# A graph layer with a mixture of experts: the first expert layer computed transposed, its weights fetched per token tile

## The chip, the core and the metric

The kernel runs on one core of a Trainium2 chip. The metric is device time in microseconds, the median of the runs; lower is better.

## The reference

Two graph convolutions with batch norm come first and are not touched. Then every one of 6,250 tokens of width 256 goes through the two of 16 experts that its gate picks:

```python
def _L0_ffn_ref(x, gate_w, gate_b, w1, b1, w2, b2, gamma, beta):
    gate_logits = x @ gate_w + gate_b                    # 16 experts
    topk_vals, topk_idx = jax.lax.top_k(gate_logits, 2)
    topk_w = jax.nn.softmax(topk_vals, axis=-1)
    h = jax.nn.relu(jnp.einsum('bsh,ehf->bsef', x, w1) + b1)      # 256 -> 512
    expert_out = jnp.einsum('bsef,efh->bseh', h, w2) + b2         # 512 -> 256
    sel = jnp.take_along_axis(expert_out, topk_idx[:, :, :, None], axis=2)
    moe = jnp.sum(topk_w[..., None] * sel, axis=2)
    y = x + moe
    ...                                                  # layer norm of y
x = x + _L0_gnn_ref(_layernorm(x), ...)                  # two graph convolutions
x = x + _L0_ffn_ref(_layernorm(x), ...)
```

## The kernel before

The gate part takes 25 blocks of up to two tiles of 128 tokens, normalizes them, multiplies by the gate weights and stores the tokens in DRAM; meanwhile all first-layer weights (8 MB) are loaded into SBUF. The route part picks two experts for each token and sorts the token copies into 114 tiles of 128 slots, each tile for one expert; three quarters of the second-layer weights are loaded there. The expert part runs the tiles in a software pipeline: GpSimd gathers the tokens of tile t, TensorE transposes them, multiplies by the first weights of the tile's expert, transposes the hidden values, and multiplies by the second weights; ScalarE and VectorE copy between, and GpSimd adds the results to sums in DRAM by a scatter. In each round TensorE takes, in this order, the input transposes of tile t, the hidden transposes of t-2, the first layer of t-1 and the second layer of t-2. All values are float32; a float32 product is two passes in the trace, a transpose is one.

Of the kernel before, what the change touches and what calls it, by code (L numbers as in the profile page):

```python
# [23 lines left out]
F32 = mybir.dt.float32  # L24
# [5 lines left out]
ALU = mybir.AluOpType  # L30
# [29 lines left out]
MT = -(-(2 * N + (P - 1) * NE) // P)  # L60
# [1116 lines left out]
def gate_stage(nc, m, x, gate_w, gate_b, beta, ew1):  # L1177
    RING = 3
    with ExitStack() as ctx:
# [28 lines left out]
        with nc.Block() as block:  # L1208
# [47 lines left out]
            @block.scalar  # L1256
            def _(act):
                def normalize(b):
                    n = tiles_of(b)
                    act.wait_ge(s_zt[b % 4], 16 * (b // 4 + 1))  # L1260
                    wait(act, s_zb, b - RING + 1)
                    for c in range(2):
                        last = act.activation(zn[b % RING][:, 0:n, c, :], zt[b % 4][:, 0:n, c, :], ACT.Identity, bias=m.offset[:, c:c + 1],
                                              scale=m.scale[:, c:c + 1])
                    last.then_inc(s_zn, 1)

                def spread(b):
                    if tiles_of(b) == 2:
                        r = b % RING
                        act.wait_ge(s_shift, b + 1)  # L1270
                        wait(act, s_xt, b - RING + 1)
                        wait(act, s_kept[r], 16 * (b // RING))
                        act.activation(xn[r][:, 1, :], x1[r][:, 1, :], ACT.Identity, bias=back_by[b % 2][:],
                                       scale=rstd[b % 2][:, 1:2]).then_inc(s_xna, 1)

                def copy(b):
                    n = tiles_of(b)
                    act.wait_ge(s_xt, b + 1)
                    wait(act, s_g, b - 1)
                    act.activation(xnT[b % 2][:, 0:n, :], xps[b % 2][:, 0:n * D].rearrange("p (t n) -> p t n", t=n), ACT.Copy).then_inc(s_xc, 1)  # L1280

                normalize(0)
                normalize(1)
                for k in range(2):
                    act.dma_start(m.ew1[:, k, :, :], ew1[:, k * P:(k + 1) * P, :].rearrange("e p f -> p e f")).then_inc(m.s_weights, 16)
                for b in range(NB + 2):
                    if b >= 2:
                        copy(b - 2)
                    if b + 2 < NB:
                        normalize(b + 2)  # L1290
                    if 1 <= b <= NB:
                        spread(b - 1)
                    if b < NB:
                        act.wait_ge(s_mv, b + 1)
                        wait(act, s_rstd, b - 1)
                        act.activation(root[b % 2][:], mv[b % RING][:, :, 1], ACT.Sqrt, bias=m.eps[:, 0:1]).then_inc(s_root, 1)
# [93 lines left out]
def route_stage(nc, m, eb1, ew2):  # L1390
# [7 lines left out]
    with ExitStack() as ctx:  # L1398
# [20 lines left out]
        done = sb("done", [P, MT // 2, NE], BF16)  # L1419
# [30 lines left out]
        with nc.Block() as block:  # L1450
            @block.sync
            def _(sp):
                sp.dma_start(m.acc[0:NPAD, :], m.rows[0:NPAD, 0:D]).then_inc(s_init, 16)
                sp.dma_start(rows1[:], eb1.rearrange("e (c p) -> (e c) p", p=P)).then_inc(s_b1, 16)
                for k in range(3):
                    sp.dma_start(m.ew2[k][:], ew2[:, k * P:(k + 1) * P, :].rearrange("e p f -> p e f")).then_inc(m.s_weights2, 16)
                sp.wait_ge(s_extra, 2)
                sp.dma_start(m.rows[:, D:RW].rearrange("(t p) d -> p t d", p=P), extras[:]).then_inc(s_exin, 16)
                sp.wait_ge(s_exin, 16)
                sp.wait_ge(s_init, 16)  # L1460
                sp.wait_ge(m.s_weights, 32)
# [30 lines left out]
            def _(dve):  # L1492
# [68 lines left out]
                for v in range(2):  # L1561
                    half = slice(v * (MT // 2), (v + 1) * (MT // 2))
                    step(dve.tensor_tensor(done[0:1], end[x][0:1, :].unsqueeze(1).to_broadcast([1, MT // 2, NE]),
                                           tile_f[:, half].unsqueeze(2).to_broadcast([1, MT // 2, NE]), ALU.is_le))
                    step(dve.reduce_sum(exp_f[:, half], done[0:1], AX.X))
# [78 lines left out]
def expert_stage(nc, m, ew2, eb2):  # L1644
    XE, YE = 2, 3
    with ExitStack() as ctx:
# [5 lines left out]
        def ps(name):  # L1652
# [3 lines left out]
        hid, hT = sb("hid", [P, FF], 1)[0], sb("hidT", [P, 4, P], 1)[0]  # L1656
        wsel = sb("token_weight", [P, 1], 4)
        b2 = sb("bias2_rows", [P, NE, D], 1)[0]
        xps, hps, tps, yps = ps("xe_ps"), ps("hid_ps"), ps("hidT_ps"), ps("ye_ps")
        s_in, s_sum = [sem(f"xe_in{i}") for i in range(XE)], [sem(f"ye_summed{i}") for i in range(YE)]  # L1660
        s_xt, s_xc, s_h, s_hid, s_ht, s_hc, s_y, s_yb, s_yc, s_ws, s_w2, s_b2 = (sem(n) for n in (
            "xe_transposed", "xeT_copied", "hid_ready", "hid_copied", "hid_transposed", "hidT_copied", "ye_ready", "ye_bias_ready", "ye_copied",
            "token_weight_ready", "expert_weights2_in", "bias2_in"))

        with nc.Block() as block:
            @block.sync
            def _(sp):
                sp.wait_ge(s_in[1], 16)
                sp.dma_start(m.ew2[3][:], ew2[:, 3 * P:4 * P, :].rearrange("e p f -> p e f")).then_inc(s_w2, 16)
                sp.wait_ge(s_w2, 16)  # L1670
                sp.wait_ge(m.s_weights2, 48)

            @block.gpsimd
            def _(pool):
# [6 lines left out]
                gather(0)  # L1681
                for t in range(MT + 3):
                    if t + 1 < MT:
                        gather(t + 1)
# [9 lines left out]
            def _(pe):  # L1694
                for t in range(MT + 2):
                    if t < MT:
                        pe.wait_ge(s_in[t % XE], 16 * (t // XE + 1))
                        wait(pe, s_xc, t - 1)
                        for c in range(2):
                            last = pe.transpose(xps[t % 2][:, c * P:(c + 1) * P], xe[t % XE][:, c * P:(c + 1) * P], m.ident[:])  # L1700
                        last.then_inc(s_xt, 1)
                    if 0 <= t - 2 < MT:
                        a = t - 2
                        pe.wait_ge(s_hid, a + 1)
                        wait(pe, s_hc, a - 1)
                        for c in range(4):
                            last = pe.transpose(tps[a % 2][:, c * P:(c + 1) * P], hid[:, c * P:(c + 1) * P], m.ident[:])  # L1707
                        last.then_inc(s_ht, 1)
                    if 0 <= t - 1 < MT:
                        a = t - 1  # L1710
                        if a == 0:
                            pe.wait_ge(m.s_weights, 32)
                        e = pe.value_load(m.expert[0:1, a:a + 1], min_val=0, max_val=NE - 1)
                        pe.wait_ge(s_xc, a + 1)
                        wait(pe, s_hid, a - 1)
                        for k in range(2):
                            last = pe.matmul(hps[a % 2][:], xT[a % 2][:, k, :], m.ew1[:, k, bass.ds(e, 1), :].rearrange("p o f -> p (o f)"),  # L1717
                                             start=(k == 0), stop=(k == 1))
                        last.then_inc(s_h, 1)
                    if 0 <= t - 2 < MT:  # L1720
                        a = t - 2
                        if a == 0:
                            pe.wait_ge(m.s_weights2, 48)
                            pe.wait_ge(s_w2, 16)
                        e = pe.value_load(m.expert[0:1, a:a + 1], min_val=0, max_val=NE - 1)
                        pe.wait_ge(s_hc, a + 1)
                        wait(pe, s_yc, a - 1)
                        for k in range(4):
                            last = pe.matmul(yps[a % 2][:, 0:D], hT[:, k, :], m.ew2[k][:, bass.ds(e, 1), :].rearrange("p o f -> p (o f)"),  # L1729
# [4 lines left out]
            def _(act):  # L1734
                act.dma_start(b2[:].rearrange("p e n -> p (e n)"),
                              eb2.rearrange("e n -> (e n)").rearrange("(a n) -> a n", a=1).to_broadcast([P, NE * D])).then_inc(s_b2, 16)
                for t in range(MT + 2):
                    if t < MT:
                        act.wait_ge(s_xt, t + 1)
                        wait(act, s_h, t - 1)  # L1740
# [9 lines left out]
                    if 1 <= t <= MT:  # L1750
                        a = t - 1
                        act.wait_ge(s_h, a + 1)
                        wait(act, s_ht, a)
                        act.activation(hid[:], hps[a % 2][:], ACT.Copy).then_inc(s_hid, 1)  # L1754

            @block.vector
            def _(dve):
                for t in range(MT + 3):
                    if 0 <= t - 2 < MT:
                        e = dve.value_load(m.expert[0:1, t - 2:t - 1], min_val=0, max_val=NE - 1)  # L1760
# [6 lines left out]
                    if 0 <= t - 2 < MT:  # L1767
                        a = t - 2
                        dve.wait_ge(s_ht, a + 1)
                        wait(dve, s_y, a)  # L1770
                        for c in range(4):
                            last = dve.tensor_scalar(hT[:, c, :], tps[a % 2][:, c * P:(c + 1) * P], m.b1t[:, bass.ds(e * 4 + c, 1)], 0.0,  # L1772
                                                     ALU.add, ALU.max)
                        last.then_inc(s_hc, 1)
                    if t < MT:
# [4 lines left out]
                                                 in1=xe[t % XE][:, D:D + 1], op0=ALU.mult, op1=ALU.add).then_inc(s_ws, 1)  # L1780

# [110 lines left out]
def program(nc, x, src, dst, w0, b0, g0, bt0, w1, b1, g1, bt1, gate_w, gate_b, ew1, eb1, ew2, eb2, gamma, beta, out):  # L1892
# [12 lines left out]
    m.s_weights, m.s_weights2 = nc.alloc_semaphore("expert_weights_in"), nc.alloc_semaphore("expert_weights2_in_early")  # L1905
    with ExitStack() as ctx:
# [43 lines left out]
        with ExitStack() as big:  # L1950
# [3 lines left out]
            m.ew1 = big_sb("ew1", [P, 2, NE, FF], F32)  # L1954
            m.b1t = big_sb("b1_columns", [P, NE * FF // P], F32)
            gate_stage(nc, m, x, gate_w, gate_b, beta, ew1)
            m.sem.renew()
            m.ew2 = [big_sb(f"ew2_{k}", [P, NE, D], F32) for k in range(3)]
            route_stage(nc, m, eb1, ew2)
            routing.close()  # L1960
            m.ew2.append(big_sb("ew2_3", [P, NE, D], F32))
            m.sem.renew()
            expert_stage(nc, m, ew2, eb2)
# [23 lines left out]
```

## Time and profile before

| what | value |
|---|---|
| median of 3 runs | 2334.76 us (2332.41 to 2334.98) |
| profiled execution, span | 2334.8 us |
| TensorE busy | 2008.8 us, 86% |
| VectorE, ScalarE, GpSimd busy | 1205.3, 1076.2, 479.4 us |
| gate part | about 1567 to 1671 us of the span |
| ScalarE's queue issues the second 4 MB of first weights | 1570.96, for 8.50 us |
| route part | about 1671 to 1766 us |
| expert part | about 1766 to 2240 us |
| TensorE busy in 1900 to 2100 | 200.0 of 200 us, at full granted clock |

The profiled execution's own time is its span; the table's stretches are read from the timeline. Busy times of different engines overlap.

### The profile page before, as it was taken

The numbers are of one execution on the slowest core, as the hardware profiler recorded it, in microseconds if no ns is written. First come the engines' busy times: TensorE is split into PE (matmuls) and PEld (weight loads), VectorE is DVE, ScalarE is ACT, GpSimd is POOL, SyncE is SP. The second block draws the span as 40 slices with busy tenths as digits, with TensorE's granted clock in tenths as the row PEclk, the third lists the DMA queues.
The fourth block names the chain that finished last, engine by engine and source line by source line (L and its number), as shares of the span: only waits on it lengthen the run. The fifth ranks groups of instructions, "written<-read, shape, count | busy, mean of one in ns | idle before, by whom it ended". The sixth has DMA issues, their size and how long they took to land. (4 is left out here: it accounts for less than half of the span.)

```text
span 2334.8 us, 38181 instructions
## 1 busy us (share of the span) xinstructions
PE 2008.8 (86%) x11502; PEld 1553.6 (67%) x11502; DVE 1205.3 (52%) x2929; ACT 1076.2 (46%) x1754; POOL 479.4 (21%) x411
## 2 busy tenths in 40 slices
PE   1689999999999998799999999965527999999950
PEld 1467777777777776678888888854425666666630
DVE  6676777676777774622222222224473444444448
ACT  0357777777777775722223222214412333333324
POOL 5650000000000000000000000003323666666634
PEclk9989999999999999899999999987858999999985
DMA  3332111111111111422222222218583444444458
GB/s 97 82 126 85 64 62 64 55 59 62 64 64 50 64 62 67 128 94 88 85 80 80 80 80 83 86 50 293 166 204 106 65 64 66 66 66 64 65 112 254
DMA packets 135580, 213.39 MB, mean 91 GB/s; under 512 B 19551, under 2 KB 112093, under 8 KB 135349
## 3 DMA queue, kind: packets, MB, share of 16 engines
q1 hardware_dynamic: 105980, 160.25, 21.1%
q0 software_dynamic: 25056, 40.61, 9.9%
q10 hardware_dynamic: 4440, 11.31, 1.4%
q8 instruction: 46, 0.75, 0.1%
q14 instruction: 58, 0.47, 0.1%
HBM read 124.33 MB, written 94.22 MB: 94 GB/s over the span
## 5 line engine op out<-in xcount | busy, mean ns | idle before, releaser
L683 PE MATMUL sum_ps_b<-h,counts 128*128 128x512 f32 x2401 | 654.1, 408 | 0.0
L1166 PE MATMUL sum_ps_p<-h,wide 128*128 128x512 f32 x2401 | 559.2, 393 | 8.6 <-DVE wide L1100 8.6
L1166 PEld LDWEIGHTS sum_ps_p<-h,wide 128*128 128x128 f32 x2401 | 448.8, 189 | 100.9 <-DVE wide L1100 9.0
L683 PEld LDWEIGHTS sum_ps_b<-h,counts 128*128 128x128 f32 x2401 | 423.8, 189 | 71.9
L706 ACT ACTIVATE counts<-group_ps 128x784 fp32r<-128x784 f32 x392 | 323.9, 826 | 202.2 <-PE group_ps L674 202.1
L1248 POOL MEMSET gate_w_sb<- 128x256 f32 x1 | 0.3, 307 | 1405.2 <-POOLq L332 1405.2
L636 DVE TENSOR_TENSOR lo_onehot<-iota,loT 128x1024 bf16<-128x1024 f16 x392 | 267.5, 682 | 0.0
L674 PEld LDWEIGHTS group_ps<-key_onehot,lo_onehot 128*128 128x128 bf16 x3136 | 177.0, 116 | 101.0 <-issue 83.4
L674 PE MATMUL group_ps<-key_onehot,lo_onehot 128*128 128x98 bf16 x3136 | 227.6, 215 | 5.8 <-DVE lo_onehot L636 5.8
L1729 PEld LDWEIGHTS ye_ps<-ew,hidT 128*128 128x128 f32 x912 | 168.6, 190 | 78.5 <-issue 60.8
L630 DVE TENSOR_TENSOR key_onehot<-key_table,keyT 128x784 bf16<-128x784 f16 x392 | 218.0, 556 | 3.3 <-PE group_ps L674 2.3
L1717 PE MATMUL hid_ps<-ew,xeT 128*128 x456 | 218.1, 601 | 0.1
L1729 PE MATMUL ye_ps<-ew,hidT 128*128 x912 | 215.5, 379 | 1.4 <-DVE hidT L1772 1.4
L714 ACT ACTIVATE count_bytes<-counts 128x768 uint8<-128x768 f32 (+1 forms) x245 | 209.9, 858 | 0.0
L1688 POOL DMA_INDIRECT moe_sums<-ye,slot_target x114 | 182.0, 1596 | 132.7 <-DVE ye L1765 132.7
L540 DVE SCALAR_TENSOR_TENSOR z_p<-sum_ps_p,dis,low_p 128x256 f32<-128x256 f32 x49 | 23.7, 484 | 343.2 <-ACT low_p L534 343.2
L534 ACT ACTIVATE low_p<-sum_ps_p,dis 128x256 f32<-128x256 f32 x49 | 23.3, 475 | 341.4 <-PE sum_ps_p L1166 341.4
L1765 DVE SCALAR_TENSOR_TENSOR ye<-ye_ps,token_weight,ye 128x256 f32<-128x256 f32 x114 | 55.1, 483 | 239.2 <-PE ye_ps L1729 239.2
L1772 DVE TENSOR_SCALAR hidT<-hidT_ps,b_columns 128x128 f32<-128x128 f32 x456 | 128.4, 344 | 40.1 <-PE hidT_ps L1707 40.0
L1678 POOL DMA_INDIRECT xe<-token_rows,slot_source x114 | 112.5, 987 | 119.2 <-POOLq L332 60.3
L1741 ACT ACTIVATE xeT<-xe_ps 128x256 f32<-128x256 f32 x114 | 43.8, 384 | 166.6 <-PE xe_ps L1700 166.6
L1754 ACT ACTIVATE hid<-hid_ps 128x512 f32<-128x512 f32 x114 | 68.1, 597 | 113.3 <-PE hid_ps L1717 113.3
(244 smaller groups left out, 2063.1 us busy)
## 6 DMA issues: line engine op xcount, KB each, us to landing
counts<-count_bytes SPq DMA_DIRECT2D x49, 784.0 KB, 3.3
bytes_in<-counts SPq DMA_DIRECT2D x49, 784.0 KB, 4.4
y_parts<-moe_sums SPq DMA_DIRECT2D x48, 256.0 KB, 3.5
ew<-in_L_ffn_w ACTq DMA_DIRECT2D x2, 4096.0 KB, 30.2
ew<-in_L_ffn_w SPq DMA_DIRECT2D x4, 2048.0 KB, 17.6
moe_sums<-zero_row POOLq DMA_DIRECT2D x1, 6784.0 KB, 22.6
z_t<-zt_b SPq DMA_DIRECT2D x49, 128.0 KB, 1.7
zt_in<-z_t SPq DMA_DIRECT2D x49, 128.0 KB, 2.2
```

Of the source, the lines that this page charges most:

```text
L630: dve.tensor_tensor(out[:], m.iota2[:].unsqueeze(1).to_broadcast([P, 4, KEYS, 2]), column.rearrange("p (g c) -> p g c", g=4).unsqueeze(2). ...
L636: dve.tensor_tensor(out[:], m.iota4[:].unsqueeze(1).to_broadcast([P, 2, P, 4]), column.rearrange("p (g c) -> p g c", g=2).unsqueeze(2).to_ ...
L674: last = pe.matmul(group_ps[q % RING][:, 4 * g + c, 0:KEYS], lo1[q % AHEAD][:, g, :, c], key1[q % AHEAD][:, 2 * g + c // 2, :, c % 2], sta ...
L683: last = pe.matmul(s.sum_ps[1 - r][:], counts[1 - r][:, h, :], m.h[:, h, :, :].rearrange("p a d -> p (a d)"), start=(h == 0), stop=(h == N ...
L706: act.activation(counts[r][:, :, q * 16:(q + 1) * 16].rearrange("p h (v d) -> p h v d", d=BD), group_ps[q % RING][:, :, 0:KEYS].rearrange( ...
L714: act.activation(bytes_[1 - r][:, first:end, :], counts[1 - r][:, first:end, :].bitcast(F32), ACT.Copy).then_inc(s_byte, 1)
L1166: last = pe.matmul(s.sum_ps[r][:], counts[r][:, h, :], m.h[:, h, :, :].rearrange("p a d -> p (a d)"), start=(h == 0), stop=(h == NT - 1))
L1678: pool.indirect_dma_start(out=xe[t % XE][:], out_offset=None, in_=m.rows, in_offset=bass.IndirectOffsetOnAxis(ap=m.source[:, t:t + 1], axi ...
L1688: pool.indirect_dma_start(out=m.acc, out_offset=bass.IndirectOffsetOnAxis(ap=m.target[:, a:a + 1], axis=0), in_=ye[a % YE][:], in_offset=N ...
L1717: last = pe.matmul(hps[a % 2][:], xT[a % 2][:, k, :], m.ew1[:, k, bass.ds(e, 1), :].rearrange("p o f -> p (o f)"), start=(k == 0), stop=(k ...
L1729: last = pe.matmul(yps[a % 2][:, 0:D], hT[:, k, :], m.ew2[k][:, bass.ds(e, 1), :].rearrange("p o f -> p (o f)"), start=(k == 0), stop=(k = ...
L1772: last = dve.tensor_scalar(hT[:, c, :], tps[a % 2][:, c * P:(c + 1) * P], m.b1t[:, bass.ds(e * 4 + c, 1)], 0.0, ALU.add, ALU.max)
```

## The change

The first layer is computed with the weights as the stationary operand and the transposed tokens as the moving one, so its result is already transposed. VectorE adds the bias and clamps the lower half of it and ScalarE the upper half. The first weights no longer stay in SBUF: SyncE fetches the 512 KB of each tile's expert into a ring of three. The token and result rings have four buffers. The last quarter of the second weights is loaded in the route part. The count of tiles is 113.

```diff
-MT = -(-(2 * N + (P - 1) * NE) // P)
+MT = (2 * N + (P - 1) * NE) // P
 ... gate_stage
-                for k in range(2):
-                    act.dma_start(m.ew1[:, k, :, :], ew1[:, k * P:(k + 1) * P, :].rearrange("e p f -> p e f")).then_inc(m.s_weights, 16)
 ... route_stage
-                for k in range(3):
+                for k in range(4):
                     sp.dma_start(m.ew2[k][:], ew2[:, k * P:(k + 1) * P, :].rearrange("e p f -> p e f")).then_inc(m.s_weights2, 16)
-                sp.wait_ge(m.s_weights, 32)
 ... expert_stage
-    XE, YE = 2, 3
+    XE, YE, WE = 4, 4, 3
-        hid, hT = sb("hid", [P, FF], 1)[0], sb("hidT", [P, 4, P], 1)[0]
+        hT = sb("hidT", [P, 4, P], 2)
+        w1 = sb("ew1_now", [P, 2, FF], WE)
 ... SyncE
-                sp.wait_ge(s_in[1], 16)
-                sp.dma_start(m.ew2[3][:], ew2[:, 3 * P:4 * P, :].rearrange("e p f -> p e f")).then_inc(s_w2, 16)
+                for t in range(MT):
+                    e = sp.value_load(m.expert[0:1, t:t + 1], min_val=0, max_val=NE - 1)
+                    wait(sp, s_h1, t - WE + 1)
+                    sp.dma_start(w1[t % WE][:].rearrange("p k f -> p (k f)"),
+                                 ew1[bass.ds(e, 1), :, :].rearrange("o (p k) f -> p (o k f)", k=2)).then_inc(s_w1[t % WE], 16)
 ... TensorE
-                            last = pe.transpose(xps[t % 2][:, c * P:(c + 1) * P], xe[t % XE][:, c * P:(c + 1) * P], m.ident[:])
+                            last = pe.transpose(xps[t % 2][:, c * P:(c + 1) * P], xe[t % XE][:, c:D:2], m.ident[:])
-                        pe.wait_ge(s_hid, a + 1)
-                        for c in range(4):
-                            last = pe.transpose(tps[a % 2][:, c * P:(c + 1) * P], hid[:, c * P:(c + 1) * P], m.ident[:])
-                        for k in range(2):
-                            last = pe.matmul(hps[a % 2][:], xT[a % 2][:, k, :], m.ew1[:, k, bass.ds(e, 1), :].rearrange("p o f -> p (o f)"),
-                                             start=(k == 0), stop=(k == 1))
+                        pe.wait_ge(s_w1[a % WE], 16 * (a // WE + 1))
+                        for c in range(4):
+                            half = (hps0 if c < 2 else hps1)[a % 2]
+                            for k in range(2):
+                                last = pe.matmul(half[:, (c % 2) * P:(c % 2 + 1) * P], w1[a % WE][:, k, c * P:(c + 1) * P], xT[a % 2][:, k, :],
+                                                 start=(k == 0), stop=(k == 1))
+                            if c % 2 == 1:
+                                last.then_inc(s_h0 if c == 1 else s_h1, 1)
 ... ScalarE
-                        act.activation(hid[:], hps[a % 2][:], ACT.Copy).then_inc(s_hid, 1)
+                        e = act.value_load(m.expert[0:1, a:a + 1], min_val=0, max_val=NE - 1)
+                        for c in range(2, 4):
+                            last = act.activation(hT[a % 2][:, c, :], hps1[a % 2][:, (c - 2) * P:(c - 1) * P], ACT.Relu, bias=m.b1t[:, bass.ds(e * 4 + c, 1)])
 ... VectorE
-                        for c in range(4):
-                            last = dve.tensor_scalar(hT[:, c, :], tps[a % 2][:, c * P:(c + 1) * P], m.b1t[:, bass.ds(e * 4 + c, 1)], 0.0,
-                                                     ALU.add, ALU.max)
+                        for c in range(2):
+                            last = dve.tensor_scalar(hT[a % 2][:, c, :], hps0[a % 2][:, c * P:(c + 1) * P], m.b1t[:, bass.ds(e * 4 + c, 1)], 0.0,
+                                                     ALU.add, ALU.max)
```

## Rows read from the trace of the kernel before

**Rows 1.** Timeline, TensorE, one tile: start us, us, engine, line, operation, out<-in.

```profile
2005.27 0.38 PE L1700 MATMUL xe_ps<-ident,xe 128*128 128x128 f32 x2
...
2005.49 0.60 PE L1707 MATMUL hidT_ps<-ident,hid 128*128 128x128 f32 x4
...
2005.93 1.88 PE L1717 MATMUL hid_ps<-ew,xeT 128*128 x4
...
2007.65 1.89 PE L1729 MATMUL ye_ps<-ew,hidT 128*128 x8
```

**Rows 2.** Timeline, TensorE, the gate's products of one block.

```profile
1643.12 1.06 PE L1320 MATMUL gate_ps<-gate_w_sb,xnT 128*128 128x128 f32 x8
```

**Rows 3.** Windows: stretch, its us, five engines' busy us (instructions), clock, DMA share, GB/s.

```profile
1581.00:1600.00 19.00, 10.10 (x44) 8.50 (x42) 8.48 (x33) 8.04 (x18) 5.75 (x4) 0.55 1.06 382
...
1640.00:1660.00 20.00, 10.90 (x89) 9.49 (x88) 12.87 (x53) 12.00 (x27) 8.29 (x6) 1.00 0.74 210
...
1900.00:2100.00 200.00, 200.00 (x879) 138.82 (x878) 84.33 (x293) 72.35 (x146) 126.26 (x98) 1.00 0.42 65
```

More of the change, by code:

```diff
@@ L59 @@
 GOOD, BAD = 0, 1
-MT = -(-(2 * N + (P - 1) * NE) // P)
+MT = (2 * N + (P - 1) * NE) // P
+MH = (MT + 1) // 2
 RW = D + 2
@@ L1171, in _, with gate_stage @@
                     steps(pe, step)
-def gate_stage(nc, m, x, gate_w, gate_b, beta, ew1):
+def gate_stage(nc, m, x, gate_w, gate_b, beta):
     RING = 3
@@ L1418, in route_stage @@
         start = sb("expert_start", [P, NE])
-        done = sb("done", [P, MT // 2, NE], BF16)
+        done = sb("done", [P, MH, NE], BF16)
         slot_f, slot_i, part_i = sb("slot_f", [P, NT, 2]), sb("slot_i", [P, COLS], I32), sb("slot_part", [P, COLS], I32)
@@ L1559, in eight @@
                     return t[:, 8 * g:8 * g + 8].rearrange("p (g c) -> p g c", g=2).unsqueeze(2).to_broadcast([P, 2, n, 4])
[L1561 to L1565, printed above, removed]
+                for first, last in ((0, MH), (MH, MT)):
+                    n = last - first
+                    step(dve.tensor_tensor(done[0:1, 0:n], end[x][0:1, :].unsqueeze(1).to_broadcast([1, n, NE]),
+                                           tile_f[:, first:last].unsqueeze(2).to_broadcast([1, n, NE]), ALU.is_le))
+                    step(dve.reduce_sum(exp_f[:, first:last], done[0:1, 0:n], AX.X))
                 step(dve.tensor_scalar(m.expert[:], exp_f[:], float(NE - 1), None, ALU.min))
@@ L1641, in _, with expert_stage @@
                     last.then_inc(s_used, 1)
-def expert_stage(nc, m, ew2, eb2):
-    XE, YE = 2, 3
+def expert_stage(nc, m, ew1, eb2):
+    XE, YE, WE = 4, 4, 3
     with ExitStack() as ctx:
@@ L1655, in expert_stage @@
         xe, xT, ye = sb("xe", [P, RW], XE), sb("xeT", [P, 2, P], 2), sb("ye", [P, D], YE)
-        hid, hT = sb("hid", [P, FF], 1)[0], sb("hidT", [P, 4, P], 1)[0]
+        hT = sb("hidT", [P, 4, P], 2)
+        w1 = sb("ew1_now", [P, 2, FF], WE)
         wsel = sb("token_weight", [P, 1], 4)
         b2 = sb("bias2_rows", [P, NE, D], 1)[0]
-        xps, hps, tps, yps = ps("xe_ps"), ps("hid_ps"), ps("hidT_ps"), ps("ye_ps")
+        xps, hps0, hps1, yps = ps("xe_ps"), ps("hidT_lower_ps"), ps("hidT_upper_ps"), ps("ye_ps")
         s_in, s_sum = [sem(f"xe_in{i}") for i in range(XE)], [sem(f"ye_summed{i}") for i in range(YE)]
-        s_xt, s_xc, s_h, s_hid, s_ht, s_hc, s_y, s_yb, s_yc, s_ws, s_w2, s_b2 = (sem(n) for n in (
-            "xe_transposed", "xeT_copied", "hid_ready", "hid_copied", "hid_transposed", "hidT_copied", "ye_ready", "ye_bias_ready", "ye_copied",
-            "token_weight_ready", "expert_weights2_in", "bias2_in"))
+        s_w1 = [sem(f"expert_weights1_in{i}") for i in range(WE)]
+        s_xt, s_xc, s_h0, s_h1, s_hv, s_ha, s_y, s_yb, s_yc, s_ws, s_b2 = (sem(n) for n in (
+            "xe_transposed", "xeT_copied", "hidT_lower_ready", "hidT_upper_ready", "hidT_by_vector", "hidT_by_scalar", "ye_ready", "ye_bias_ready", "ye_copied",
+            "token_weight_ready", "bias2_in"))
         with nc.Block() as block:
@@ L1667, in _ @@
             def _(sp):
-                sp.wait_ge(s_in[1], 16)
-                sp.dma_start(m.ew2[3][:], ew2[:, 3 * P:4 * P, :].rearrange("e p f -> p e f")).then_inc(s_w2, 16)
-                sp.wait_ge(s_w2, 16)
-                sp.wait_ge(m.s_weights2, 48)
+                for t in range(MT):
[3 more added lines that the diff above has]
+                                 ew1[bass.ds(e, 1), :, :].rearrange("o (p k) f -> p (o k f)", k=2)).then_inc(s_w1[t % WE], 16)
+                for r in range(WE):
+                    sp.wait_ge(s_w1[r], 16 * ((MT + WE - 1 - r) // WE))
+                sp.wait_ge(m.s_weights2, 64)
             @block.gpsimd
@@ L1679, in gather @@
                                             in_offset=bass.IndirectOffsetOnAxis(ap=m.source[:, t:t + 1], axis=0)).then_inc(s_in[t % XE], 16)
-                gather(0)
+                for t in range(XE - 1):
+                    gather(t)
                 for t in range(MT + 3):
-                    if t + 1 < MT:
-                        gather(t + 1)
+                    if t + XE - 1 < MT:
+                        gather(t + XE - 1)
                     if t >= 3:
@@ L1699, in _ @@
                         for c in range(2):
-                            last = pe.transpose(xps[t % 2][:, c * P:(c + 1) * P], xe[t % XE][:, c * P:(c + 1) * P], m.ident[:])
+                            last = pe.transpose(xps[t % 2][:, c * P:(c + 1) * P], xe[t % XE][:, c:D:2], m.ident[:])
                         last.then_inc(s_xt, 1)
-                    if 0 <= t - 2 < MT:
-                        a = t - 2
-                        pe.wait_ge(s_hid, a + 1)
-                        wait(pe, s_hc, a - 1)
-                        for c in range(4):
-                            last = pe.transpose(tps[a % 2][:, c * P:(c + 1) * P], hid[:, c * P:(c + 1) * P], m.ident[:])
-                        last.then_inc(s_ht, 1)
                     if 0 <= t - 1 < MT:
                         a = t - 1
-                        if a == 0:
-                            pe.wait_ge(m.s_weights, 32)
-                        e = pe.value_load(m.expert[0:1, a:a + 1], min_val=0, max_val=NE - 1)
+                        pe.wait_ge(s_w1[a % WE], 16 * (a // WE + 1))
                         pe.wait_ge(s_xc, a + 1)
-                        wait(pe, s_hid, a - 1)
-                        for k in range(2):
-                            last = pe.matmul(hps[a % 2][:], xT[a % 2][:, k, :], m.ew1[:, k, bass.ds(e, 1), :].rearrange("p o f -> p (o f)"),
-                                             start=(k == 0), stop=(k == 1))
-                        last.then_inc(s_h, 1)
+                        wait(pe, s_hv, a - 1)
+                        wait(pe, s_ha, a - 1)
+                        for c in range(4):
[5 more added lines that the diff above has]
+                                last.then_inc(s_h0 if c == 1 else s_h1, 1)
                     if 0 <= t - 2 < MT:
@@ L1722, in _ @@
                         if a == 0:
-                            pe.wait_ge(m.s_weights2, 48)
-                            pe.wait_ge(s_w2, 16)
+                            pe.wait_ge(m.s_weights2, 64)
                         e = pe.value_load(m.expert[0:1, a:a + 1], min_val=0, max_val=NE - 1)
-                        pe.wait_ge(s_hc, a + 1)
+                        pe.wait_ge(s_hv, a + 1)
+                        pe.wait_ge(s_ha, a + 1)
                         wait(pe, s_yc, a - 1)
                         for k in range(4):
-                            last = pe.matmul(yps[a % 2][:, 0:D], hT[:, k, :], m.ew2[k][:, bass.ds(e, 1), :].rearrange("p o f -> p (o f)"),
+                            last = pe.matmul(yps[a % 2][:, 0:D], hT[a % 2][:, k, :], m.ew2[k][:, bass.ds(e, 1), :].rearrange("p o f -> p (o f)"),
                                              start=(k == 0), stop=(k == 3))
@@ L1739, in _ @@
                         act.wait_ge(s_xt, t + 1)
-                        wait(act, s_h, t - 1)
+                        wait(act, s_h1, t - 1)
                         act.activation(xT[t % 2][:].rearrange("p c n -> p (c n)"), xps[t % 2][:, 0:D], ACT.Copy).then_inc(s_xc, 1)
@@ L1751, in _ @@
                         a = t - 1
-                        act.wait_ge(s_h, a + 1)
-                        wait(act, s_ht, a)
-                        act.activation(hid[:], hps[a % 2][:], ACT.Copy).then_inc(s_hid, 1)
+                        e = act.value_load(m.expert[0:1, a:a + 1], min_val=0, max_val=NE - 1)
+                        act.wait_ge(s_h1, a + 1)
+                        wait(act, s_y, a - 1)
+                        for c in range(2, 4):
+                            last = act.activation(hT[a % 2][:, c, :], hps1[a % 2][:, (c - 2) * P:(c - 1) * P], ACT.Relu, bias=m.b1t[:, bass.ds(e * 4 + c, 1)])
+                        last.then_inc(s_ha, 1)
             @block.vector
@@ L1758, in _ @@
                 for t in range(MT + 3):
-                    if 0 <= t - 2 < MT:
-                        e = dve.value_load(m.expert[0:1, t - 2:t - 1], min_val=0, max_val=NE - 1)
+                    if 0 <= t - 1 < MT:
+                        e = dve.value_load(m.expert[0:1, t - 1:t], min_val=0, max_val=NE - 1)
                     if t >= 3:
@@ L1766, in _ @@
                                                  op0=ALU.mult, op1=ALU.add).then_inc(s_yc, 1)
[L1767 to L1770, printed above, removed]
-                        for c in range(4):
-                            last = dve.tensor_scalar(hT[:, c, :], tps[a % 2][:, c * P:(c + 1) * P], m.b1t[:, bass.ds(e * 4 + c, 1)], 0.0,
-                                                     ALU.add, ALU.max)
-                        last.then_inc(s_hc, 1)
                     if t < MT:
@@ L1780, in _ @@
                                                  in1=xe[t % XE][:, D:D + 1], op0=ALU.mult, op1=ALU.add).then_inc(s_ws, 1)
+                    if 0 <= t - 1 < MT:
+                        a = t - 1
+                        dve.wait_ge(s_h0, a + 1)
+                        wait(dve, s_y, a - 1)
+                        for c in range(2):
+                            last = dve.tensor_scalar(hT[a % 2][:, c, :], hps0[a % 2][:, c * P:(c + 1) * P], m.b1t[:, bass.ds(e * 4 + c, 1)], 0.0,
+                                                     ALU.add, ALU.max)
+                        last.then_inc(s_hv, 1)
 def combine_stage(nc, m, gamma, out):
@@ L1904, in program @@
     m.sem = Semaphores(nc)
-    m.s_weights, m.s_weights2 = nc.alloc_semaphore("expert_weights_in"), nc.alloc_semaphore("expert_weights2_in_early")
+    m.s_weights2 = nc.alloc_semaphore("expert_weights2_in")
     with ExitStack() as ctx:
@@ L1952, in big_sb @@
                 return big.enter_context(nc.sbuf_tensor(name, shape, dt))
-            m.ew1 = big_sb("ew1", [P, 2, NE, FF], F32)
             m.b1t = big_sb("b1_columns", [P, NE * FF // P], F32)
-            gate_stage(nc, m, x, gate_w, gate_b, beta, ew1)
+            gate_stage(nc, m, x, gate_w, gate_b, beta)
             m.sem.renew()
-            m.ew2 = [big_sb(f"ew2_{k}", [P, NE, D], F32) for k in range(3)]
+            m.ew2 = [big_sb(f"ew2_{k}", [P, NE, D], F32) for k in range(4)]
             route_stage(nc, m, eb1, ew2)
             routing.close()
-            m.ew2.append(big_sb("ew2_3", [P, NE, D], F32))
             m.sem.renew()
-            expert_stage(nc, m, ew2, eb2)
+            expert_stage(nc, m, ew1, eb2)
         combine_stage(nc, m, gamma, out)
```

## The prediction

> In the expert stage TensorE sets the pace. In steady state a tile starts its two input transposes at 2005.27, the four hidden transposes at 2005.49, the first layer at 2005.93 and the second at 2007.65: 0.22, 0.44 and 1.72 us, and the second layer is as long as the first (1.89 against 1.88 us of busy time), so one tile takes 4.10 us [rows 1]. TensorE was busy for all of 1900 to 2100 [rows 3].
>
> The change takes the hidden transposes out. The first layer keeps its 1,024 columns in two passes, but as 16 passes of 128 columns, each behind a weight load of its own. That is no dearer if such a load hides behind a pass. The gate's 128-column products are of that form: eight in 1.06 us, so 0.13 us each at most [rows 2]; the 128-column transposes go at 0.11 [rows 1]. I take 0.11, 1.76 us for the layer, and 3.70 us for a tile. That is 0.40 us less in each of 113 tiles, 45 us, and 4 us for the tile that is dropped.
>
> The weights now come at 512 KB per tile, about 140 GB/s. The DMA share is 0.42 at 65 GB/s in steady state, and 1.06 carried 382 GB/s [rows 3]; the estimate is 0.47 + 0.39 = 0.86. They are fetched three tiles deep, so I expect them hidden.
>
> The gate part loses its weight traffic: 44 matmuls in 19 us beside it, against 89 in 20 us later, with 16 to a block, is 6.9 us against 3.6 [rows 3]. With the 8.5 us for which ScalarE issued the load, I take 15 us; a low clock keeps the rest. The first weights compete with the first gathers at the start of the experts: 3 us back.
>
> The sum is 2335 - 45 - 4 - 15 + 3 = 2274 us. The strongest way to slower: the weight stream delays gathers and scatters, so that a tile waits for DMA at about 4.5 us, 45 us more in place of 45 less, and about 2364 us. I predict 2274 us, 2246 to 2318; faster 0.83, within 0.2% 0.04, slower 0.13.

## The result and the profile after

The changed kernel takes 2272.35 us (2271.31 to 2275.46, 4 runs) against 2334.87 us beside it: ratio 0.973, 95% interval 0.9719 to 0.9742, or 62.5 us less. The prediction was 2274.0 us, range 2246 to 2318.

The profiled execution spans 2273.7 us against 2334.8. Read by stretches of the two timelines, the 61 us lie here (each length from a first instruction to a last one):

| stretch | before, us | after, us | difference |
|---|---|---|---|
| start of the span to the gate part's first transfer | 1567.0 | 1569.7 | +2.7 |
| gate part, first transfer to last store issued | 115.8 | 102.7 | -13.1 |
| route part, to the last slot table | 82.4 | 81.6 | -0.8 |
| to the first gather | 2.0 | 2.0 | 0 |
| expert part, first gather to last scatter | 484.6 | 434.5 | -50.1 |
| to the end | 83.0 | 83.2 | +0.2 |

The gate part is counted here up to the issue of its last store, about 12 us past the 1671 us that stands above, and the route part is shorter by as much.

One tile of the expert part in steady state, from the timeline of TensorE in the changed kernel (start us, us, engine, line, operation, out<-in):

```profile
2000.80 0.39 PE L1705 MATMUL xe_ps<-ident,xe 128*128 128x128 f32 x2
...
2001.03 1.06 PE L1716 MATMUL hidT_lower_ps<-xeT,ew_now 128*128 128x128 f32 x8
...
2001.92 1.06 PE L1716 MATMUL hidT_upper_ps<-xeT,ew_now 128*128 128x128 f32 x8
...
2002.82 1.89 PE L1729 MATMUL ye_ps<-ew,hidT 128*128 x8
...
2004.54 0.39 PE L1705 MATMUL xe_ps<-ident,xe 128*128 128x128 f32 x2
```

Read by starts, because the busy times hold pipelined tails: transposes 0.23, first layer 1.79, second layer 1.72, together 3.74 us. Beside [rows 1] the 0.44 us of hidden transposes are gone and the first layer is 0.07 us longer. The windows of the changed kernel answer to [rows 3] (stretch, its length, busy us and instructions of TensorE, its weight loads, VectorE, ScalarE and GpSimd, granted clock, DMA share, GB/s):

```profile
1581.00:1600.00 19.00, 12.35 (x58) 10.75 (x56) 8.84 (x36) 9.00 (x20) 5.74 (x4) 0.55 0.56 167
1640.00:1660.00 20.00, 11.35 (x93) 9.94 (x92) 12.58 (x51) 11.61 (x27) 7.84 (x6) 1.00 0.71 205
1900.00:2100.00 200.00, 200.00 (x1396) 189.35 (x1395) 65.68 (x216) 81.34 (x214) 137.91 (x107) 1.00 0.90 213
```

TensorE is still busy for all 200 us of the steady stretch, now at a DMA share of 0.90 in place of 0.42. The DMA view of that stretch splits the share by queue (packets, MB, share of the 16 engines; q0 holds gathers and scatters, q1 the weights) and gives the median time to landing in its last column:

```profile
q0 software_dynamic: 10274, 14.05, 51.4%
q1 hardware_dynamic: 7730, 28.19, 37.9%
...
ew_now<-in_L_ffn_w SPq DMA_DIRECT2D x53, 512.0 KB, 4.4
moe_sums<-ye,slot_target POOLq DMA_INDIRECT x54, 5.5
xe<-token_rows,slot_source POOLq DMA_INDIRECT x53, 4.4
```

The same view of the kernel before:

```profile
q0 software_dynamic: 9362, 12.77, 41.7%
...
xe<-token_rows,slot_source POOLq DMA_INDIRECT x49, 2.8
```

A gather lands 4.4 us after its issue in place of 2.8, yet TensorE waits for none of them here: between 1780 and 2180 the waits view of TensorE is empty.

### The profile page after: what moved, and what is told of

Its sections match the earlier page's. It is cut to its first block and busy times, and to the rows that moved or that the text cites. A ratio compares the mean times of both kernels' runs of the same rounds, so it can differ in the third digit from the quotient of the medians.

```text
span 2273.7 us, 40245 instructions
## 1 busy us (share of the span) xinstructions
PE 1961.6 (86%) x12388; PEld 1628.5 (72%) x12388; DVE 1146.7 (50%) x2697; ACT 1077.3 (47%) x1864; POOL 476.2 (21%) x409
## 5 line engine op out<-in xcount | busy, mean ns | idle before, releaser
L1693 POOL DMA_INDIRECT moe_sums<-ye,slot_target x113 | 180.3, 1595 | 104.4 <-DVE token_weight L1774 92.6
L1729 PEld LDWEIGHTS ye_ps<-ew,hidT 128*128 128x128 f32 x904 | 163.2, 190 | 17.5
L1716 PE MATMUL hidT_lower_ps<-xeT,ew_now 128*128 128x128 f32 x904 | 120.4, 276 | 0.3 <-DMA ew_now<-in_L_ffn_w 0.3
L1716 PE MATMUL hidT_upper_ps<-xeT,ew_now 128*128 128x128 f32 x904 | 120.0, 276 | 0.0
L1716 PEld LDWEIGHTS hidT_lower_ps<-xeT,ew_now 128*128 128x128 f32 x904 | 111.6, 194 | 0.7 <-DMA ew_now<-in_L_ffn_w 0.7
```

The lines of the kernel that those rows point to most:

```text
L1693: pool.indirect_dma_start(out=m.acc, out_offset=bass.IndirectOffsetOnAxis(ap=m.target[:, a:a + 1], axis=0), in_=ye[a % YE][:], in_offset=N ...
L1716: last = pe.matmul(half[:, (c % 2) * P:(c % 2 + 1) * P], w1[a % WE][:, k, c * P:(c + 1) * P], xT[a % 2][:, k, :], start=(k == 0), stop=(k ...
L1729: last = pe.matmul(yps[a % 2][:, 0:D], hT[a % 2][:, k, :], m.ew2[k][:, bass.ds(e, 1), :].rearrange("p o f -> p (o f)"), start=(k == 0), st ...
```

## The experiments

The first four each put back or take out one thing in the changed kernel; the fifth joins two of these edits. Four of them shared the runs of the kernel before, 2335.29 us; the fifth stood beside 2337.85 us.

### The first layer as it was

```diff
-  for c in range(4):                       # 16 passes of 128 columns
-      for k in range(2):
-          pe.matmul(half[...], w1[a % WE][:, k, c * P:(c + 1) * P], xT[a % 2][:, k, :], ...)
+  for c in range(4):                       # hidden transposes of tile t-2, ahead of this
+      pe.transpose(tps[a % 2][:, c * P:(c + 1) * P], hid[:, c * P:(c + 1) * P], m.ident[:])
+  for k in range(2):                       # 4 passes of 512 columns
+      pe.matmul(hps[a % 2][:], xT[a % 2][:, k, :], w1[a % WE][:, k, :], ...)
```

The diff is a sketch of TensorE's part. ScalarE again copies the hidden values, VectorE does all four bias steps, and hidden values and their transposes have one buffer each, as before the change.

> The changed kernel with its first layer as before: two products of 512 columns per half, the hidden values copied and transposed on TensorE, all four bias steps on VectorE. The weights are still fetched per tile, the rings stay deep, 113 tiles. Theory (TensorE's round sets the expert part, and the change shortened it): a tile goes from 3.74 back to 4.10 us, 0.36 x 113 = 41 us, so about 2313 us (2308 to 2318). Rival (the gain in the expert part comes from moving data earlier and in deeper rings, and the layer's form matters little): 2285 us or less.

Measured: 2315.15 us (2311.64 to 2316.74), 42.8 us more than the changed kernel. The rounds on TensorE's timeline are those of before:

```profile
2002.05 0.39 PE L1705 MATMUL xe_ps<-ident,xe 128*128 128x128 f32 x2
2002.28 0.60 PE L1712 MATMUL hidT_ps<-ident,hid 128*128 128x128 f32 x4
2002.71 1.88 PE L1720 MATMUL hid_ps<-ew_now,xeT 128*128 128x512 f32 x4
2004.43 1.89 PE L1730 MATMUL ye_ps<-ew,hidT 128*128 x8
2006.16 0.39 PE L1705 MATMUL xe_ps<-ident,xe 128*128 128x128 f32 x2
```

2006.16 - 2002.05 is 4.11 us, and TensorE is busy for all of 1900 to 2100 in this kernel too. So the form of the first layer alone, with the copies that belong to it, is worth 0.37 us a tile, with the weights fetched and the deep rings in place. The rival falls.

### The load put back into the gate part

```diff
+  for k in range(2):
+      act.dma_start(m.spare1[:, k, :, :], ew1[:, k * P:(k + 1) * P, :].rearrange("e p f -> p e f")).then_inc(m.s_spare, 16)
```

> The changed kernel with the 8 MB load of first weights put back into the gate part, into a buffer that nothing reads. Theory (the load delayed the gate part by ScalarE's stuck issue, by full DMA engines and by a low clock that lasted longer): the gate part is 13 us longer, as between the two traces, so about 2285 us (2281 to 2290). Rival (the gate part's 13 us came from something else, the new layout of buffers or chance): under 2276 us.

Measured: 2286.13 us (2283.03 to 2288.6), 13.8 us more. From its first transfer to its last store the gate part takes 116.5 us again. The timeline of this run shows ScalarE's queue stuck in the issue, and ScalarE and the weight loads of TensorE idle behind it (bracket: idle before):

```profile
1572.82 8.90 ACTq L1287 DMA_DIRECT2D spare<-in_L_ffn_w  x1
1581.77 1.09 ACT L1265 ACTIVATE zn<-zt_gate,bn_offset,bn_scale 128x256 f32<-128x256 f32 x2 [8.07 <-issue]
1582.93 0.72 PEld L1307 LDWEIGHTS z_back_ps<-ident,zn 128*128 128x128 f32 x4 [8.46 <-issue]
```

The gate term as a whole is shown to be the load's. How it divides among the stuck issue, the full DMA engines and the low clock, this run doesn't separate.

### No weight stream

```diff
-  for t in range(MT):
+  for t in range(WE):
       e = sp.value_load(...)
-      wait(sp, s_h1, t - WE + 1)
```

TensorE's wait for the weights is cut down to these three fetches as well.

> The changed kernel with only the first three tiles' weights fetched; every later tile multiplies by what the ring then holds, so the first layer uses the wrong expert's weights, and the work on all engines stays the same. Theory (the fetches hide completely behind TensorE): within 4 us of 2272. Rival (the fetches slow TensorE's own passes, which is why the first layer takes 1.79 us and not 1.72): 0.07 x 113 = 8 us less, 2264 us or lower.

Measured: 2270.68 us (2267.75 to 2272.87), 1.7 us less than the changed kernel; the runs of the two overlap (2271.31 to 2275.46 for the changed kernel). The windows and the DMA view of this kernel:

```profile
1900.00:2100.00 200.00, 200.00 (x1391) 189.23 (x1390) 65.21 (x214) 81.24 (x215) 138.43 (x108) 1.00 0.45 71
```

```profile
q0 software_dynamic: 10188, 13.96, 44.5%
...
xe<-token_rows,slot_source POOLq DMA_INDIRECT x54, 2.8
```

The DMA share halves and gathers land in 2.8 us again, but TensorE runs the same number of passes (1391 against 1396). Its first layer still takes 1.79 us, from 2003.50 to 2005.29 on TensorE's timeline. So the stream costs nothing that can be told, and the 0.07 us that the first layer is longer are not its doing; what they come from stays open.

### Short rings

```diff
-    XE, YE, WE = 4, 4, 3
+    XE, YE, WE = 2, 3, 3
```

> The changed kernel with the rings as before the change: two token buffers and three result buffers in place of four and four. Theory (TensorE's round sets the pace and a gather that lands 4.3 us after its issue still has over 1 us to spare): within 6 us of 2272. Rival (under the weight stream the gathers and scatters are late, and only the deep rings hide them): a wait for a DMA in most tiles, 20 us or more on top, 2292 us or higher.

Measured: 2282.85 us (2279.99 to 2287.5), 10.5 us more: between the two expectations, outside the theory's. TensorE is no longer busy throughout (windows), and it waits for gathers (waits, 1780 to 2180: us in total, times, longest):

```profile
1900.00:2100.00 200.00, 194.50 (x1330) 180.04 (x1329) 62.72 (x204) 77.90 (x206) 132.09 (x103) 1.00 0.85 203
```

```profile
PEld xe_ps L1705 <- DMA xe<-token_rows,slot_source: 18.4, 23, 1.4
PE xe_ps L1705 <- DMA xe<-token_rows,slot_source: 9.4, 15, 1.0
```

(PEld is the weight load ahead of a pass.) I had left the gather over 1 us to spare from its median time; but gathers scatter, in the changed kernel from 4.0 to 5.7 us around a median of 4.3 in this stretch, and in 15 to 23 tiles TensorE waited, up to 1.0 us before a pass and 1.4 before a load. Two rings were shortened at once; as no engine waited for a scatter between 1780 and 2180, the token ring is the one that mattered, by the trace and not by a run of its own.

### Short rings and no weight stream

Both edits above together.

> The changed kernel with two token buffers and three result buffers and, at the same time, only the first three tiles' weights fetched (the first layer then uses the wrong expert's weights; the work on the engines is the same). With the short rings alone the kernel took 2282.85 us, 10.5 over the changed kernel, and TensorE waited now and then for a gather. Theory (the weight stream delays the gathers, from 2.8 us to over 4 us to landing, and only then is a ring of two too short): within 4 us of the 2270.68 us of the kernel without stream and with deep rings. Rival (the shorter round alone, 3.74 in place of 4.10 us, makes the ring too short, stream or not): 2277 us or more.

Measured: 2268.57 us (2268.06 to 2273.24), ratio 0.9712 (0.9696 to 0.9728) to the kernel before, against 0.9717 (0.97 to 0.9733) with deep rings and no stream. The windows of this kernel:

```profile
1900.00:2100.00 200.00, 200.00 (x1391) 189.24 (x1391) 65.31 (x214) 80.94 (x214) 137.93 (x107) 1.00 0.46 72
```

TensorE is busy throughout, and the rival falls. The shorter round alone doesn't need the deep rings; the round and the stream together do.

## Why the prediction was right

The main cause of the 62.5 us is TensorE's round in the expert part. It went from 4.10 to 3.74 us a tile while TensorE was busy without a gap both before and after; 0.36 us in 113 tiles is 41 us, and the dropped tile, at one old round, is another 4. No run tested the dropped tile alone; but from the first to the last second-layer product it was 462.8 us before and 416.8 after, 46 less, which is the two together. With the old form of the first layer put back alone, the kernel took 2315.15 us, 42.8 more than the changed kernel. The second cause is the gate part, 13 us: with its 8 MB load put back alone, the kernel took 2286.13 us, 13.8 more.

- *The hidden transposes go, 0.44 us a tile.* Right. The round lost what their starts showed, less what the new form of the layer added.
- *The 16 short passes cost no more than the four long ones if the load hides behind the pass; I took 0.11 us each.* Right in kind, slightly small: eight passes take 0.89 us, so 0.112 us each and 1.79 us for the layer, against 1.72 before and 1.76 forecast. Whatever of the 16 weight loads isn't hidden fits into these 0.07 us; what makes them up stays open, since the layer took 1.79 us without the weight stream too. The Trainium skill, "TensorE: Matmul & The Clock Gate", section "LDWEIGHTS (loading the stationary operand)", gives a load of 128 columns as 128/1.2, 107 ns. The trace doesn't time a load by itself (its rows list one with 192 ns, overlapping its neighbours); a load and a pass together go at 112 ns, which leaves room for a load of 107.
- *45 us from the round.* It was 41 us: 0.36 in place of 0.40 us a tile.
- *The stream fits: DMA share 0.86 as 0.47 for gathers and scatters and 0.39 for the weights, and it stays hidden because the weights are fetched three tiles deep.* The share stood at 0.90, 0.51 and 0.38, and the stream stayed hidden: with it taken away the time was 2270.68 us, 1.7 less. But the reason that I gave, three weight buffers, left the gathers out; the number of weight buffers itself was not varied. The stream slowed the gathers from 2.8 to 4.4 us to landing, and what hid that were the deeper rings, by the waits the four token buffers. With the token and result rings of before the kernel took 2282.85 us, 10.5 more, with TensorE waiting for gathers and no engine for a scatter; with those rings and no stream it took 2268.57 us, as fast as the kernel with deep rings and no stream. That gathers and weights share the engines, whichever queue issues them, is what the Trainium skill says in "DMA: Bandwidth & Descriptors", section "Issuing engines are not separate DMA queues"; the landing times here agree.
- *The gate part gives 15 us: 8.5 us of stuck issue, and blocks that take 6.9 us beside the load and would take 3.6 without it, while a low clock keeps the rest.* The size was right, 13.1 us in the trace and 13.8 by the run with the load put back, but the parts were not. The stores of its blocks show three pieces. These are stores of the kernel before, on SyncE's timeline:

```profile
1582.45 0.37 SPq L1242 DMA_DIRECT2D token_rows<-xn  x1
1586.82 0.37 SPq L1242 DMA_DIRECT2D token_rows<-xn  x1
1594.37 0.37 SPq L1242 DMA_DIRECT2D token_rows<-xn  x1
1600.61 0.37 SPq L1242 DMA_DIRECT2D token_rows<-xn  x1
1606.91 0.37 SPq L1242 DMA_DIRECT2D token_rows<-xn  x1
1612.25 0.37 SPq L1242 DMA_DIRECT2D token_rows<-xn  x1
1617.59 0.37 SPq L1242 DMA_DIRECT2D token_rows<-xn  x1
1621.24 0.37 SPq L1242 DMA_DIRECT2D token_rows<-xn  x1
```

  And of the kernel after:

```profile
1580.15 0.37 SPq L1243 DMA_DIRECT2D token_rows<-xn  x1
1583.78 0.37 SPq L1243 DMA_DIRECT2D token_rows<-xn  x1
1589.11 0.37 SPq L1243 DMA_DIRECT2D token_rows<-xn  x1
1594.45 0.37 SPq L1243 DMA_DIRECT2D token_rows<-xn  x1
1599.79 0.37 SPq L1243 DMA_DIRECT2D token_rows<-xn  x1
1603.44 0.37 SPq L1243 DMA_DIRECT2D token_rows<-xn  x1
```

  Counted from the gate part's start (1567.0 and 1569.7), the first store is 5.0 us earlier; so much, and not 8.5, is what the stuck issue cost. The next four steps take 19.6 in place of 24.5 us, 4.9 us, with the DMA engines no longer full; without the load three of the four still take 5.33 to 5.34 us, at a granted clock of 0.50 in 1585 to 1595, and not 3.6. Then the kernel before has two more blocks at 5.34 us, where the kernel after already goes at 3.65: 3.4 us, which the forecast had left to the low clock. The three make 13.3. That each piece has the cause named here is read from the two traces; only their sum was tested.
- *The experts' start gives 3 us back.* The sign was wrong. From the first gather to the first second-layer product it took 19.0 us before and 14.8 after, 4 us less. I had thought only of the weights that now compete with the first gathers. The first transposes do come later, 7.8 us after the first gather against 7.0, and still 7.6 with the rings of before, so the weights may cost up to 0.8 us there; no run started without them. What I left out is the 2 MB load that the old start held and the change moved into the route part. In the kernel before it was issued just ahead of the next gather, and TensorE then waited:

```profile
1774.49 0.38 SPq L1669 DMA_DIRECT2D ew<-in_L_ffn_w  x1
1775.19 0.95 POOL L1678 DMA_INDIRECT xe<-token_rows,slot_source  x1 [5.61 <-PE xe_ps L1700]
...
1782.01 0.44 PE L1700 MATMUL xe_ps<-ident,xe 128*128 128x128 f32 x2 [2.75 <-DMA xe<-token_rows,slot_source]
```

  The DMA view of 1773 to 1783 in the kernel before has the load and the two gathers behind it (size and median time to landing):

```profile
ew<-in_L_ffn_w SPq DMA_DIRECT2D x1, 2048.0 KB, 9.1
xe<-token_rows,slot_source POOLq DMA_INDIRECT x2, 6.8
```

  In steady state a gather landed in 2.8 us. After the wait the first layer ran once more at a low clock (0.57 in 1782 to 1786; 3.34 us to the next start in place of 1.72). That the load is the reason is an inference: from the first gather to the first weight load of the second layer took 18.3 us before, and 14.7 to 15.2 in the changed kernel and in all the variants, whatever they did to the layer, the gate part, the stream or the rings. No run put the load back.

The terms forecast were -45, -4, -15 and +3 us; measured they were -41, -4, -13 and -4. That the total is within 2 us is luck: the start, 7 us off, made up for the two terms that were 6 us too large together. The main term, the round, was right by its mechanism.

The strongest way to slower, a stream that makes tiles wait for gathers, is a real mechanism. It appeared, at 10.5 us above the changed kernel and not at 90, when the rings were short.

## What to carry to other kernels

When one engine is busy without a gap, price a change by the starts of its own instructions in one round: the removed 0.44 us a tile, less 0.07 for the new form, came out in the total. Choosing which operand is stationary so that a product comes out already transposed saves the transposes; here 16 short passes with a load each cost nearly what four long ones did (1.79 against 1.72 us). When weights are streamed beside gathers, check whether the gather ring still covers the slowest gather: here the stream cost nothing that can be told with four token and four result buffers, and with two and three the kernel was 10.5 us slower.

## What the runs showed of the hardware that was not expected

- The queue of gathers and scatters took 51.4% of the DMA engines' time beside the weight stream and 44.5% without it, for about the same bytes (14.05 and 13.96 MB in 200 us), so the two queues' shares, measured apart, do not simply add.
- Of two issues of 4 MB in pieces of 2 KB, one right after the other, the first took ScalarE's queue 0.42 us and the second 8.5 us (0.44 and 8.9 us when put back), and ScalarE's next instruction waited behind it, though nothing that it needed was in that load.
- In the gate part TensorE is busy for little more than half the time, yet the pace went with its clock: a block took 5.34 us at a granted clock of 0.50 (1.2 GHz) and 3.65 us at 1.00 (2.4 GHz), in the kernel without the weight load too, where the DMA share stood at 0.53 (1590 to 1595) and 0.72 (1605 to 1615). TensorE sat idle for 1.66 us before a block's first products at either clock. In the kernel before, the windows show the clock at 0.84 in 1595 to 1605, back at 0.50 in 1605 to 1615, after TensorE had run 28 instructions in 10 us, and at 0.98 in 1615 to 1625; in the kernel after it was at 1.00 from 1605 on.
